# Degrees by TensorE, the end of turn 1 by pairs of graphs, and new orders of all engines

## The chip, the cores and the metric

The kernel runs on the 8 cores of one Trainium2 chip. Each core takes 8 of the 64 graphs and nothing is exchanged. The metric is the device time of the slowest core, in microseconds (us). Engines are named TensorE (PE, with its weight loads as PEld), VectorE (DVE), ScalarE (ACT), GpSimd (POOL) and SyncE (SP).

## What is computed

The input is 64 graphs of 128 nodes with 64 features and a dense 0/1 adjacency matrix with a full diagonal. Four graph layers follow each other, each with a residual and a layer norm over the features:

```
h0 = norm(x  + PNA(x))       # messages q_j: mean, max, min, std over neighbours,
                             # 13 blocks (x, and the four times 1, log-degree, 1/log-degree)
h1 = norm(h0 + adj @ (h0 W) + bias)
h2 = norm(h1 + MLP(h1 + weighted quantiles 0.25/0.5/0.75 of h1 over thinned neighbours))
h3 = norm(h2 + (adj @ h2) / (degree + 1))
```

The degree is the row sum of the adjacency matrix; it scales the mean, the variance and the last layer. The matrix is symmetric. For the third layer a node with more than 10 neighbours drops every second or so (the skips), symmetrically.

## The kernel before, in words

A core works its 8 graphs in two turns of G = 4 graphs, turn 0 and turn 1; two graphs of a turn are a pair (PAIRS = 2). There are no loops on the fast path. Each engine runs an order written out by hand: `TENSOR_ORDER` and `TENSOR_LAST`, `SCALAR_ORDER`, `SCALAR_LAST`, `VECTOR_ORDER`, `VECTOR_LAST`, `GPSIMD_ORDER`. An entry `name:arguments@turn` calls the function of that name in `tensor_steps`, `scalar_steps` and so on; each function waits on semaphores and issues a few instructions. Engines run in order, so an entry that waits holds all that stands behind it. Between the ORDER and the LAST lists all engines wait for `over_c`, a flag that tells whether a general path is needed (it is not for these inputs).

What the entries do, in the order of the data:

- `nb` compares the adjacency with a mask of the diagonal (neighbours, `linkT`); `kc` counts them on TensorE; `gt` compares the counts with thresholds, which lie in the constants `constf`; `lv`, `la`, `pl` and `P` place the nodes by number of neighbours, so that nodes with many stand first, and make the permutation `Pb`. `rk`, `rke` rank the neighbours; `so1`, `k1` sort the ranks' columns (`key1`).
- `h0` makes one-hot matrices for each of 13 neighbour numbers from `key1`; `g0` gathers messages by TensorE in two parts for each graph into one of two PSUM banks, `ring0` and `ring1`, taken in turns, each freed by ScalarE's copy `e0`. `tr` folds the copies to maxima (and minima) on VectorE, for the two halves h = 0 and 1 of the graphs.
- `qp`, `q1`, `q2`, `qo`, `pm`, `pl` make the messages in three bf16 parts; `ng` their negatives; `ss`, `ac`, `asq`, `we`, `rl`, `sd`, `mt`, `mts` mean and deviation.
- `rs` (L1282) sums the rows of a second copy of the adjacency, `adjR`, laid out by rows and brought by a transfer of its own; `f1`, `f2`, `f3` make the factors that depend on the degree.
- `ymx`, `ya`, `yb`, `yc` with ScalarE's `yme`, `yse` and VectorE's `za`, `zb` multiply by the weights; `n0q` squares, `rt:0` takes the root, `nx:0` gives `x1`.
- `b1`, `b1e`, `b2x`, `b2` are the second layer; `b2x` puts the bias and x1 into the bank (x1 by an f32 product with the identity); `n1q`, `rt:1`, `nx:1` give `x2`, and `r1`, `r2` split it into bf16 parts.
- `sk`, `ne`, `dr`, `va`, `vt`, `rk2`, `so2`, `k2`, `h2`, `s2`, `cr`, `sg` thin the neighbours and make the one-hots of the third layer; `g2`, `e2` gather; `so:a-b` runs steps a to b of a sorting network of 66 steps on VectorE; `wr` makes weights of the ranks in the ring, `wg` multiplies by them in three groups (ranks 0 and 1; 2 and 3; the rest), `ax` sums on TensorE.
- `o2e`, `c2`, `c2e`, `c3`, `y2e`, `c4` (with `c4x` for bias and x2) are the MLP, back in the old order of nodes; `n2q`, `rt:2`, `nx:2` give x3; `c6` is the last product, `n3q`, `ep`, `rt:3`, `nx:3` the last norm; `store` sends the turn's result off. Each of them takes the four graphs of a turn at once.
- `wu` is a product of zeros into `ring1` (512 columns), and `kw` two such products into another bank. They compute nothing: they fill TensorE's queue.
- `wc`, `ws`, `bi`, `bs` centre weights and biases, on GpSimd and VectorE.

In the profile nearly all matmuls stand at L471 (`add`) and L474 (`new`), the helpers.

Of the kernel before, what the change touches and what calls it, by code (L numbers as in the profile page):

```python
# [158 lines left out]
class Turn:  # L159
# [31 lines left out]
    o2e@0 c2e@0 y2e@0 n2q@0 rt:2@0 o2e@1 c2e@1 y2e@1 n3q@0 n2q@1 rt:2@1 rt:3@0 n3q@1 rt:3@1"""
VECTOR_ORDER = """
# [1587 lines left out]
```

## Time and profile before

| what | us |
|---|---|
| median of 3 runs (lowest, highest) | 103.12 (102.34, 104.33) |
| the profiled execution's own time | 102.06 |
| its span on the slowest core | 100.2 |
| spans of the 8 cores | 97.9 to 100.2 |
| busy in the span: PE, DVE, ACT, POOL | 85.3, 74.0, 47.8, 25.2 |

The span runs from the first to the last instruction; the execution's own time has 1.9 us around it. Part of PE's busy time is `wu` and `kw`. A busy share is an average over stages: what a change is worth is read where it takes place.

### The profile page before, as it was taken

The numbers are of one execution on the slowest core, as the hardware profiler recorded it, in microseconds if no ns is written. First come the engines' busy times: TensorE is split into PE (matmuls) and PEld (weight loads), VectorE is DVE, ScalarE is ACT, GpSimd is POOL, SyncE is SP. The second block draws the span as 40 slices with busy tenths as digits, with TensorE's granted clock in tenths as the row PEclk, the third lists the DMA queues.
The fourth block names the chain that finished last, engine by engine and source line by source line (L and its number), as shares of the span: only waits on it lengthen the run. The fifth ranks groups of instructions, "written<-read, shape, count | busy, mean of one in ns | idle before, by whom it ended". The sixth has DMA issues, their size and how long they took to land.

```text
span 100.2 us, 1945 instructions; the slowest of 8 cores (97.9 to 100.2 us)
## 1 busy us (share of the span) xinstructions
PE 85.3 (85%) x593; PEld 55.9 (56%) x593; DVE 74.0 (74%) x341; ACT 47.8 (48%) x164; POOL 25.2 (25%) x73
## 2 busy tenths in 40 slices
PE   6926999699989999779999998669999897999820
PEld 2303657454757875545589874234686464887420
DVE  5604599989989894988989999990899999300420
ACT  1400477758999539888751641414201440034540
POOL 5617879877777700000000000000000000000000
PEclk9996699999999999999999999999999999999985
DMA  0879920000000000000000000000000000000011
GB/s 0 143 181 355 287 82 0 0 10 3 0 0 3 0 0 7 0 0 3 0 0 0 7 0 0 0 0 0 3 7 0 0 0 0 0 0 7 0 60 61
DMA packets 2020, 3.05 MB, mean 30 GB/s; under 512 B 499, under 2 KB 1398, under 8 KB 2006
## 3 DMA queue, kind: packets, MB, share of 16 engines
q1 hardware_dynamic: 1712, 2.57, 8.8%
q10 hardware_dynamic: 294, 0.32, 1.5%
q8 instruction: 6, 0.10, 0.4%
q14 instruction: 8, 0.07, 0.2%
HBM read 2.62 MB, written 0.26 MB: 29 GB/s over the span
## 4 chain that ended last, share of the span: by engine, by line
DVE 46%; PE 31%; ACT 8%; DMA 7%; issue 6%; DVEq 0%
DVE hot L1508 8%; PE ring L471 7%; DVE slot L1508 7%; DMA adjT<-adj_cols_dram 7%; DVE slot L1416 6%; PE ring L474 6%; PE rest L471 5%; PE pna L474 4%; PE pna L471 4%; ACT sq L983 3%; DVE hot L1369 3%; PE adj L474 2%; DVE hot L1380 2%; DVE drop L1345 2%; DVE hot L1519 2%
## 5 line engine op out<-in xcount | busy, mean ns | idle before, releaser
L474 PE MATMUL ring<-all_zero 128*128 128x512 bf16 x37 | 12.6, 469 | 1.0 <-DVE all_zero L1288 1.0
L471 PE MATMUL ring<-hot,parts 128*128 128x512 bf16 (+1 forms) x48 | 11.1, 341 | 0.2 <-DVE hot L1369 0.2
L959 ACT ACTIVATE slot<-ring 128x512 f32<-128x512 f32 (+1 forms) x16 | 8.1, 515 | 2.3 <-PE ring L471 2.3
L1416 DVE TENSOR_TENSOR slot<-slot 128x32 f32<-128x32 f32 (+5 forms) x36 | 8.6, 289 | 0.6 <-ACT slot L959 0.2
L1508 DVE TENSOR_TENSOR slot<-slot 128x32 f32<-128x32 f32 (+5 forms) x34 | 8.4, 276 | 0.0
L1508 DVE TENSOR_TENSOR hot<-slot 128x32 f32<-128x32 f32 (+5 forms) x34 | 8.1, 273 | 0.0
L474 PE MATMUL pna<-constb 128*128 128x512 bf16 x30 | 7.6, 379 | 0.0
L474 PEld LDWEIGHTS ring<-all_zero 128*128 128x128 bf16 x37 | 4.1, 123 | 4.6 <-issue 2.9
L1022 ACT ACTIVATE slot<-ring 128x384 f32<-128x384 f32 (+1 forms) x8 | 4.1, 509 | 5.6 <-PE ring L471 5.6
L471 PEld LDWEIGHTS ring<-hot,parts 128*128 128x128 bf16 x48 | 4.5, 98 | 3.2 <-DVE hot L1369 0.8
L474 PE MATMUL ring<-emp,rowsel 128*128 128x384 bf16 (+1 forms) x16 | 5.1, 317 | 1.5 <-issue 1.0
L1468 DVE TENSOR_TENSOR st<-st,rows 128x4 f32<-128x4 f32 x2 | 0.3, 162 | 8.0 <-ACT sq L983 8.0
L1017 ACT ACTIVATE x2T<-rest 128x256 f32<-128x256 f32 x2 | 0.8, 384 | 10.4 <-PE rest L471 10.4
L1508 DVE TENSOR_TENSOR hot<-hot 128x32 f32<-128x32 f32 (+5 forms) x24 | 5.7, 264 | 0.0
L1508 DVE TENSOR_TENSOR slot<-hot 128x32 f32<-128x32 f32 (+5 forms) x22 | 5.4, 266 | 0.0
L474 PE MATMUL ring<-sgnT,table 128*128 128x128 bf16 (+2 forms) x14 | 3.4, 240 | 1.8 <-DVE hot L1519 1.8
L1519 DVE TENSOR_TENSOR hot<-hot,ring 128x256 f32<-128x256 f32 (+2 forms) x8 | 2.6, 344 | 3.0 <-PE ring L471 3.0
L983 ACT ACTIVATE sq<-adj 128x64 f32<-128x64 f32 x16 | 3.4, 225 | 2.9 <-PE adj L471 2.9
L872 ACT ACTIVATE rankT<-rest,constf 128x512 bf16<-128x512 f32 x2 | 1.4, 704 | 6.7 <-PE rest L471 6.7
L474 PEld LDWEIGHTS ring<-sgnT,table 128*128 128x128 bf16 x14 | 1.4, 100 | 5.5 <-issue 3.8
L1380 DVE TENSOR_SCALAR hot<-key 128x512 bf16<-128x512 bf16 (+5 forms) x22 | 4.2, 234 | 0.3
L471 PE MATMUL ring<-hot,rest 128*64 128x384 bf16 (+1 forms) x32 | 4.3, 337 | 0.1
(243 smaller groups left out, 228.9 us busy)
## 6 DMA issues: line engine op xcount, KB each, us to landing
adjT<-adj_cols_dram SPq DMA_DIRECT2D x2, 256.0 KB, 7.0
adjR<-adj_rows_dram SPq DMA_DIRECT2D x1, 512.0 KB, 9.7
weights<-w_rest_dram SPq DMA_DIRECT2D x1, 480.5 KB, 8.9
xT<-x_t_dram SPq DMA_DIRECT2D x2, 128.0 KB, 6.9
out_dram<-xo SPq DMA_DIRECT2D x2, 128.0 KB, 2.7
constb<-consts_b_dram ACTq DMA_DIRECT2D x1, 176.5 KB, 6.9
rowsel<-sel_rows_dram SPq DMA_DIRECT2D x1, 169.0 KB, 9.6
table<-tables_dram SPq DMA_DIRECT2D x1, 160.0 KB, 9.2
```

The lines of the kernel that those rows point to most:

```text
L471: return nc.tensor.matmul(*a, start=False, stop=True, skip_group_check=True, **k)
L474: return nc.tensor.matmul(*a, start=True, stop=True, skip_group_check=True, **k)
L872: A(flat(rankT[t.b][:, :, :]), PZ[t.b][:, :], ACT.Relu, bias=not_member).then_inc(s["rank"], 1)
L959: A(slot0[t.b][:, graph_of(k), lo:hi], ring[fill_at["g0", t.n, 2 * k + j][0]][:, 0:hi - lo], ACT.Copy).then_inc(s["slot0"], 1)
L983: last = A(sq[t.b][:, g, :], z[:, g, :], ACT.Square, accum_out=st[t.b][:, 0, g:g + 1])
L1022: A(slot2[t.b][:, c, lo:hi], ring[fill_at["g2", t.n, 2 * c + j][0]][:, 0:hi - lo], ACT.Copy).then_inc(s["slot2"], 1)
L1345: last = V.scalar_tensor_tensor(out=drop[t.b][:, g, :], in0=near[t.b][:, g, :], scalar=other(g), in1=drop[t.b][:, g, :], op0=ALU.is_equal, ...
L1369: V.tensor_scalar(hot[t.b][:, :, OFF0[k]:OFF0[k] + CAP0[k]], key1[t.b][:, :, 0:CAP0[k]], k + 1.0, None, ALU.is_equal).then_inc(s["hot0"], 1)
L1380: V.tensor_scalar(hot2[t.b][:, :, OFF2[k]:OFF2[k] + CAP2[k]], key2[t.b][:, :, 0:CAP2[k]], k + 1.0, None, ALU.is_equal).then_inc(s["hot2"], 1)
L1416: mark((what, t.n, h), V.tensor_tensor(dst, dst, src, ALU.max))
L1508: mark(("sort", t.n, k), V.tensor_tensor(low if is_min else wire(t, b, 1 - sb_, width), low, high, ALU.min if is_min else ALU.max))
L1519: last = V.tensor_tensor(ranked(t, r), ranked(t, r), w, ALU.mult)
```

## The change

- **Degrees.** The transfer `adj_rows` (512 KB), `adjR` and VectorE's `rs` are gone. `dg` multiplies each graph's `adjT` by a column of ones on TensorE, in f32, into one column of `ring0`; `f1` waits for both turns and copies the eight columns out; the first `g0` waits for that copy (`deg_read`).
- **Thresholds.** `constf` comes in two transfers; the one with thresholds and small constants is second in SyncE's queue, the larger after x of turn 0.
- **x1 by ScalarE.** `b1x` copies x1 into the bank of layer 2; `b2x` adds only the bias to it.
- **Turn 1's last steps by pairs.** `o2e`, `c2`, `c2e`, `c3`, `y2e`, `c4`, `n2q`, `rt:2`, `nx:2`, `c6`, `n3q`, `ep`, `rt:3`, `nx:3` and the store of turn 1 are done for graphs 0 and 1, then 2 and 3. The second pair has banks of its own: `ring0`, `ring1` and turn 0's `PZ`.
- **Weights of ranks.** `wg` waits for the last sorting step that touches its ranks (61, 64 and 65 of 0 to 65) rather than for the last of all.
- **Orders.** All lists but GpSimd's are written anew. `wu` goes from 37 to 21, `kw` from 15 to 16. GpSimd also sets the column of ones.

```diff
 def sync_fast(sp):
     sp.dma_start(adjT[0][:, :, :], adj_cols[:, 0:G, :]).then_inc(adj_in[0], 16)
+    sp.dma_start(constf[:, THR:CF], consts_f[:, THR:CF]).then_inc(thr_in, 16)
     sp.dma_start(xT[0][:, :, :], x_t[:, 0:PAIRS, :]).then_inc(x_in[0], 16)
-    sp.dma_start(constf[:, :], consts_f).then_inc(consts_in, 16)
+    sp.dma_start(constf[:, 0:THR], consts_f[:, 0:THR]).then_inc(consts_in, 16)
...
-    sp.dma_start(adjR[:, :, :], adj_rows).then_inc(rows_in, 16)
...
+def dg(t):
+    pe.wait_ge(adj_in[t.b], 16)
+    pe.wait_ge(made, 1)
+    for g in range(G):
+        last = new(ring[0][:, t.b * G + g:t.b * G + g + 1], adjT[t.b][:, g, :], unit[:, :])
+    last.then_inc(deg_ps, 1)
...
 def g0(t, k, j):
     if k == j == 0:
+        pe.wait_ge(deg_read, 1)
...
-def rs(t):
-    dve.wait_ge(rows_in, 16)
-    mark(("deg", t.n), V.tensor_reduce(counts[:, 1, t.graphs], adjR[:, t.graphs, :], AX.X, ALU.add))
...
 def f1(t):
-    need(("deg", TURNS - 1))
+    dve.wait_ge(deg_ps, TURNS)
     deg = counts[:, 1, :]
+    own(V.tensor_copy(deg, ring[0][:, 0:B]))
+    dve.sem_inc(deg_read, 1)
...
+def b1x(t):
+    act.wait_ge(s["x1"], given(t))
+    A(PA[t.b][:, 0:C], flat(x1[t.b][:, :, :]), ACT.Copy).then_inc(s["x1_in"], 1)
...
 def wg(t, f):
-    need(("sort", t.n, len(steps) - 1))
+    need(("sort", t.n, final_step(f)))
...
+def hidden(t, c):
+    return ring[0] if c == 1 else PQ[t.b]
+def second(t, c):
+    return ring[1] if c == 1 else PZ[t.b]
+def third(t, c):
+    return PZ[0] if c == 1 else PA[t.b]
...
-def c2(t):
-    pe.wait_ge(s["o2T"], given(t))
+def c2(t, c=None):
+    pe.wait_ge(s["o2T"], ready(t, c))
+    own_x = x2T[t.b][:, mine(c), :]
+    n = own_x.shape[1] * N
     for a in range(2):
-        last = new(PQ[t.b][:, C * a:C * a + C], w1t[:, a, :], flat(x2T[t.b][:, :, :]))
+        last = new(hidden(t, c)[:, n * a:n * a + n], w1t[:, a, :], own_x.rearrange("p c n -> p (c n)"))
     last.then_inc(s["hT_ps"], 1)
...
-for n in range(TURNS):
+for n in range(TURNS - 1):
     store(nc.sync, Turn(n))
+for c in range(PAIRS):
+    store(nc.sync, Turn(TURNS - 1), c)
```

The new orders, cut to the places that the prediction speaks of:

```diff
 TENSOR_ORDER
+    ... wu:11@0 rk@0 kc@0 dg@0 lv@0
+    wu:12@0 qp@0 dg@1 so1@0 q1@0 kc@1 rk@1 wu:13@0 wu:14@0 lv@1 q2@0 qp@1 ss@0 va@0 q1@1 g0:0-0@0 rk2@0 ...
+    ... g0:3-0@0 g0:3-1@0 ptr@0 wp@0 mt@0 ss@1 ymx:0@0 ya:0@0 yb:0@0 ymx:1@0 ya:1@0 yb:1@0 g0:0-0@1 ...
+    ... g0:3-1@1 g2:0@0 cr@1 g2:1@0 ptr@1 mt@1 ymx:0@1 ya:0@1 yb:0@1 ymx:1@1 ya:1@1 yb:1@1 yc:0@1 ...
+    ... ax:2@0 c4x@0 c2@0 c4x:0@1 kw:2@1 c3@0 wr:1@1 c4x:1@1 c4@0
 TENSOR_LAST
+    kw:3@1 kw:4@1 kw:5@1 kw:6@1 kw:7@1 kw:8@1 kw:9@1 kw:10@1 wr:2@1 ax:0@1 ax:1@1 ax:2@1 wu:15@0 wu:16@0 c2:0@1
+    c2:1@1 wu:17@0 c3:0@1 c3:1@1 c4:0@1 c4:1@1 c6@0 wu:18@0 wu:19@0 wu:20@0 c6:0@1 c6:1@1
 SCALAR_LAST
+    o2e:0@1 o2e:1@1 c2e:0@1 c2e:1@1 y2e:0@1 rt:2@0 y2e:1@1 n2q:0@1 n2q:1@1 rt:2-0@1 rt:2-1@1 n3q@0 n3q:0@1 rt:3@0
+    n3q:1@1 rt:3-0@1 rt:3-1@1
 VECTOR_ORDER
+    bz@0 nb@0 gt@0 bs@0 cd@0 ol@0 ne@0 la@0 fl@0 pl@0 nb@1 P@0 f1@0 gt@1 cd@1 h0:0-2@0 dr@0 em@0 ng@0 h0:2-13@0 ol@1
+    la@1 ws@0 fl@1 pl@1 P@1 we@0 s2@0 tr:0-0-4@0 ... tr:1-4-10@0 h0:0-8@1 ad:0-4@0 ... zb:1@0 dr@1 nx:0@0 ...
+    ... tr:0-7-10@1 ad:0-4@1 nx:1@0 r1@0 r2@0 h2:10-11@0 h2:0-4@1 s2@1 tr:1-0-7@1 h2:4-6@1 tr:1-7-10@1
+    so:0-54@0 nx:0@1 so:54-66@0 wg:0@0 wg:1@0 nx:1@1 r1@1 r2@1 h2:6-10@1 ck@1 h2:10-11@1 wg:2@0
+    so:0-62@1 wg:0@1 so:62-66@1 wg:1@1 wg:2@1
 VECTOR_LAST
+    nx:2@0 nx:2-0@1 nx:2-1@1 ep@0 ep:0@1 nx:3@0 ep:1@1 nx:3-0@1 nx:3-1@1
```

## Rows read from the trace of the kernel before

**Rows 1.** The spans and granted clocks of the cores, the slowest.

```profile
core 4: 100.2 us, clock 0.968
```

**Rows 2.** Busy time by windows: PE, PEld, DVE, ACT, POOL; then clock, DMA.

```profile
31.00:51.00 20.00, 18.56 (x146) 12.20 (x145) 17.43 (x82) 14.65 (x49) 3.10 (x10) 1.00 0.00 1
...
71.40:84.40 13.00, 12.03 (x81) 7.91 (x80) 12.96 (x70) 2.69 (x12) 0.00 (x0) 1.00 0.01 2
...
7.00:84.40 77.40, 69.49 (x513) 46.03 (x514) 67.50 (x319) 41.60 (x132) 22.14 (x57) 0.98 0.08 26
```

**Rows 3.** The chain that ended last, by engine.

```profile
DVE 46%; PE 31%; ACT 8%; DMA 7%; issue 6%; DVEq 0%
```

**Rows 4.** The timeline of the head: start, length, engine, instruction, idle before.

```profile
8.31 0.24 PE L474 MATMUL adj<-constb,linkT 128*128 128x1 bf16 x4 [2.60 <-DVE linkT L1230]
...
10.88 0.95 PEld L471 LDWEIGHTS pna<-wpre,xT 128*128 128x128 f32 x4
...
15.21 0.97 PEld L474 LDWEIGHTS pna<-QQ,adjT 128*128 128x128 f32 x8
...
16.31 1.26 DVE L1285 TENSOR_REDUCE counts<-adjR 128x4 f32<-128x512 f32 x2
...
20.60 0.82 PE L471 MATMUL ring<-hot,parts 128*128 128x512 bf16 x3 [0.18 <-DVE hot L1369]
```

**Rows 5.** The timeline where turn 1's maxima end.

```profile
48.40 1.13 DVE L1355 SCALAR_TENSOR_TENSOR adjD<-constf,rows,adjT 128x128 f32<-128x128 f32 x4
...
50.53 0.68 DVE L1416 TENSOR_TENSOR slot<-slot 128x64 f32<-128x64 f32 x2
...
50.75 0.92 PE L474 MATMUL adj<-wmm,slot 128*128 128x192 f32 x4
```

**Rows 6.** The timeline between the two sorts.

```profile
65.23 0.42 DVE L1477 TENSOR_TENSOR x<-adj,st 128x256 f32<-128x256 f32 x1
...
67.29 0.23 PE L474 MATMUL ring<-sgnT,table 128*128 128x128 bf16 x1 [0.31 <-DVE hot L1519]
...
70.59 0.47 DVE L1519 TENSOR_TENSOR hot<-hot,ring 128x144 f32<-128x144 f32 x2 [3.04 <-PE ring L471]
```

**Rows 7.** The timeline of turn 1's last steps.

```profile
84.42 0.68 PE L471 MATMUL rest<-slot,constf 128*128 128x256 f32 x2
...
87.48 0.38 ACT L1017 ACTIVATE x2T<-rest 128x256 f32<-128x256 f32 x1 [5.08 <-PE rest L471]
...
87.92 1.13 PE L474 MATMUL pna<-x2T,weights 128*128 128x256 f32 x4
...
89.09 0.69 ACT L1028 ACTIVATE hT<-pna,weights 128x512 f32<-128x512 f32 x1 [1.22 <-PE pna L474]
...
90.16 1.00 PE L474 MATMUL rest<-weights,hT 128*128 128x64 f32 x8
...
91.63 1.10 PE L471 MATMUL adj<-y,PTf 128*128 128x64 f32 x8
...
94.76 1.10 PE L474 MATMUL pna<-x,adjD 128*128 128x64 f32 x8 [0.29 <-DVE x L1477]
...
97.51 0.42 DVE L1477 TENSOR_TENSOR xo<-pna,st 128x256 f32<-128x256 f32 x1
```

**Rows 8.** The two stores, from issue to landing.

```profile
DMA to landing us min/median/max: 2.2/2.7/3.3
```

**Rows 9.** The timeline: ScalarE's copies of 256 columns in a row, one of 128.

```profile
12.35 0.38 ACT L903 ACTIVATE QQ<-pna 128x256 f32<-128x256 f32 x1
...
12.62 0.39 ACT L904 ACTIVATE QQ<-pna 128x256 f32<-128x256 f32 x1
...
35.16 0.27 ACT L976 ACTIVATE zF<-pna 128x128 f32<-128x128 f32 x1
```

**Rows 10.** Windows of the head: PE, PEld, DVE, ACT, POOL, granted clock, DMA.

```profile
8.50:9.00 0.50, 0.50 (x4) 0.17 (x2) 0.41 (x3) 0.00 (x0) 0.40 (x2) 0.50 0.86 299
...
12.00:12.50 0.50, 0.50 (x7) 0.17 (x4) 0.39 (x2) 0.43 (x2) 0.45 (x2) 1.00 0.73 187
```

More of the change, by code:

```diff
@@ L190 @@
+    ac@1 yse:1@0 e0:0-0@1 e0:0-1@1 n0q@0 rt:0@0 asq@1 e0:1-0@1 e0:1-1@1 vt@1 b1x@0 b1e@0 rk2e@1 e0:2-0@1 n1q@0
+    rt:1@0 e0:2-1@1 e0:3-0@1 k2@1 e0:3-1@1 e2:0@0 rl@1 sd@1 sg@1 e2:1@0 pte@1 mts@1 yme:0@1 yse:0@1 yme:1@1 yse:1@1
+    n0q@1 rt:0@1 b1x@1 b1e@1 n1q@1 rt:1@1 e2:0@1 e2:1@1 o2e@0 c2e@0 y2e@0 n2q@0"""
 SCALAR_LAST = """
[L191 removed]
+    o2e:0@1 o2e:1@1 c2e:0@1 c2e:1@1 y2e:0@1 rt:2@0 y2e:1@1 n2q:0@1 n2q:1@1 rt:2-0@1 rt:2-1@1 n3q@0 n3q:0@1 rt:3@0
@@ L335, in adj_kernel, with final_step @@
         far = {}
+        def final_step(f):
+            return max(k for k, (_, a, _, b, _, _, _) in enumerate(steps) if a in WFILLS[f] or b in WFILLS[f])
         def near_end(engine):
@@ L758, in wu, with wv @@
                 new(ring[1][:, :], all_zero[:, :], to_graphs(all_zero[:, :]))
+            def wv(t, k):
+                pe.wait_ge(s["busy"], 1)
+                new(ring[0][:, :], all_zero[:, :], to_graphs(all_zero[:, :]))
             def kw(t, k):
@@ L771, in c2, with c3 @@
                 last.then_inc(s["hT_ps"], 1)
-            def c3(t):
-                pe.wait_ge(s["hT"], given(t))
+            def c3(t, c=None):
+                pe.wait_ge(s["hT"], ready(t, c))
                 if not t.fast:
                     spread_bias(PZ[t.b][:, 0:C], 3, G)
-                for g in range(G):
-                    last = (new if t.fast else add)(cols(PZ[t.b], g, D), hT[t.b][:, g % 2, g // 2, :], raw[:, 2, :])
+                for g in graphs_in(c):
+                    last = (new if t.fast else add)(cols(second(t, c), g, D), hT[t.b][:, g % 2, g // 2, :], raw[:, 2, :])
@@ L794, in c4, with c6 @@
+            def c4(t, c=None):
+                pe.wait_ge(s["y2s"], ready(t, c))
+                for g in graphs_in(c):
+                    last = add(cols(third(t, c), g, D), PTf[t.b][:, g, :], y2[t.b][:, g, :])
                 last.then_inc(s["z2_ps"], 1)
-            def c6(t):
-                pe.wait_ge(s["x3"], given(t))
+            def c6(t, c=None):
+                pe.wait_ge(s["x3"], ready(t, c))
                 if t.fast:
                     pe.wait_ge(s["adjD"], given(t, G))
-                for g in range(G):
-                    last = new(cols(PQ[t.b], g, D), (adjD if t.fast else adjT)[t.b][:, g, :], x3[t.b][:, g, :])
+                for g in graphs_in(c):
+                    last = new(cols(hidden(t, c), g, D), (adjD if t.fast else adjT)[t.b][:, g, :], x3[t.b][:, g, :])
@@ L977, in yse, with square @@
                 last.then_inc(s["ys"], 1)
-            def square(t, z, ready, signal):
-                act.wait_ge(s[ready[0]], ready[1])
-                for g in range(G):
+            def square(t, z, waited, signal, graphs=range(G)):
+                act.wait_ge(s[waited[0]], waited[1])
+                for g in graphs:
                     last = A(sq[t.b][:, g, :], z[:, g, :], ACT.Square, accum_out=st[t.b][:, 0, g:g + 1])
```

201 lines of the change are left out of this document (113 added, 88 removed).

## The prediction

> **What bounds the kernel now.** I read the spans of the cores first: the slowest, core 4, takes 100.2 us at a granted clock of 0.968 [rows 1], and the others follow within 2.3 us, so no core is apart and one trace can be read for all. Then the busy time by stretches [rows 2]. VectorE is busy 17.43 of 20 us in the middle and 12.96 of 13 in the sort of turn 1, where it alone sets the pace; from 7 to 84.4 us it idles 9.9 us in all. From 84.4 us on no engine is full: that is a chain of hand-overs. The chain of waits says the same: VectorE 46%, TensorE 31%, ScalarE 8% [rows 3].
>
> Read in order, there are four stages. The head ends with turn 0's first one-hot product at 20.60 us [rows 4]. The middle ends with turn 1's maxima on VectorE at 51.2 us and is followed by TensorE's message products from 50.75 us [rows 5]. The second layer of turn 1 goes from x2 at 65.23 us to the first step of its sort, for which VectorE sat idle 3.04 us before 70.59 us [rows 6]. The tail begins when the last `ax` product is read at 87.48 us and ends with the last norm at 97.51 + 0.42 = 97.93 us [rows 7]; the store lands 2.2 to 3.3 us after its issue [rows 8].
>
> **The tail, by pairs of graphs.** Today each step waits for all four graphs: 0.38 (`o2e`), 1.13 (`c2`), 0.69 (`c2e`), 1.00 (`c3`), then `y2e`, 1.10 (`c4`), four squares, root, norm, 1.10 (`c6`), four squares, root, norm [rows 7], 97.93 - 87.45 = 10.5 us. Halved, they overlap across engines. Prices of a half: ScalarE 0.27 us for 128 columns, 0.38 for 256, and the next one starts some 0.1 us before the former has ended (0.38 long, 0.27 apart) [rows 9]; VectorE's 0.42 us norm [rows 7] shrinks in the same proportion to 0.29; TensorE half of 1.13, 1.00 and 1.10, less what only the last result takes to show (about 0.15), so 0.5 each. Laid out from 87.45: `o2e` halves end 87.75 and 87.93; `c2` 87.8 to 88.3 to 88.8; `c2e` 88.86 and 89.4; `c3` 89.0 to 89.5 to 90.0; `y2e` 89.92 and, behind turn 0's root, 90.42; `c4` 90.0 to 90.5 to 91.0; squares to 91.67; two roots to 92.1; norms to 92.5 and 92.95. Now turn 0's `c6` stands in the way: it was hidden behind `c2e`, and is put behind `c4` of turn 1, 91.0 to 92.0, with three fills of 0.21 to 92.65, 0.15 us after the first half would be ready. `c6` halves to 93.15 and 93.65, squares to 94.5, the epsilon behind turn 0's norm and root to 95.1, norms to 95.75. That is 2.2 us less. Three stores instead of two: SyncE issues each in about 0.35 us, the one before is 0.45 us ahead, so the queue costs nothing; I leave 0.1 for three transfers that overlap. Bounds: 2.6 less if TensorE's halves cost half the columns alone, 1.3 if nothing on ScalarE overlaps (first rival). **2.1 us off.**
>
> **The last sort.** Weights of ranks 0 and 1 no longer wait for the last four of 66 steps (48, 128, 96 and 16 wide, about 0.85 us by the same shapes), and turn 0's third norm (a reciprocal and 0.42 us) goes behind the last weights. TensorE needs 87.45 - 84.42 = 3.0 us for the three `ax` [rows 7], which a sooner `ax:0` only spreads out. Ahead of it now stand eight `kw` of turn 1 (two matmuls of 0.21 each, 3.4 us) after turn 0's `c4`, where six stood: they end about 0.7 us after the ranks are ready. So `ax` begins 0.3 us sooner, not 0.85, and its last group is bound by TensorE. **0.3 us off**; bounds 0 and 0.8.
>
> **The second layer of turn 1.** `wg:1@0` is put ahead of turn 1's second norm: it delays x2 by 0.66 us against the end of sort 0. In return the second product no longer waits for it (today TensorE starts that at 67.29 [rows 6], some 0.3 us after it has the first one out): 0.3 us back. `h2:6-10@1` leaves the stretch before the sort and goes into the idle 3.04 us: 0.25 back. ScalarE copies x1 into the bank in 0.38 us, beside `b1` (0.6 us on TensorE); it takes an f32 product of 0.43 us from TensorE, of which 0.2 shows since `b2` waits for ScalarE's copy of `b1`, which now stands behind. Together with the delay: **0**, bounds 0.4 either way.
>
> **The head and the middle.** The transfer of 512 KB and two reductions (16.31 us, 1.26 together [rows 4]) go; a copy of 0.25 us comes. `dg` is eight weight loads of 128x128 f32: 0.97 us for eight at full clock, 0.95 for four at the low one [rows 4]. TensorE is idle 2.6 us before 8.31 us [rows 4], its clock is 0.50 from 8.5 us and 1.00 only from 12.0 us [rows 10], so `dg@0` costs 1.9 us and stands ahead of `lv@0`: the levels come 1.1 us later, P@0 some 0.4 to 0.8. Against that the rank product goes first (now at 8.3 us, today behind the count and three fills), the key copy comes ahead of turn 1's ScalarE work, and VectorE has no reductions ahead of the one-hots. Laid out: P@0 13.9, `dg@1` to 14.3, key 15.35, drops to 18.3, one-hots of the first four levels 19.9, so 0.7 us before today's 20.60. The thresholds' own transfer gives nothing: today's comparison waited for the count, not for them; its issue (0.43 us) delays x by as much, and qp has room now, behind `dg@0`. The weights' row sums go from 13.7 to 21.3 us; their centring on GpSimd has 1.5 us less room and `wp` still comes later.
>
> In the middle VectorE's set of work up to turn 1's maxima is the same but for those two reductions. `ad@1` (1.13 us at 48.40 [rows 5]) leaves the place between two folds. I laid the new order out with today's durations: turn 0's maxima 32.9, turn 1's last slot copy 46.1, turn 1's maxima 50.2 instead of 51.2; TensorE, with `g2` and `cr` ahead, starts `ymx` at 50.1 instead of 50.75 and has the same work from there. VectorE idles 1.5 us before turn 0's last fold in this layout, where ScalarE's table load lies. **0.9 us off**; bounds: 0.6 slower (the late levels, nothing recovered) and 2.3 less (of VectorE's 9.9 us of idling [rows 2], 3.0 lie in front of the sort; a better order could use at most about a third of the rest, 2.3).
>
> **The sum.** 2.1 + 0.3 + 0 + 0.9 = 3.3 us. The profiled execution took 102.06 us, 1.9 around its span of 100.2, so 98.8. The three timed runs have a median of 103.12; over all four the middle is 102.7, 0.65 above the profiled one. I forecast **99.4 us**.
>
> **The rivals.**
> First, the halves do not overlap on ScalarE. Five pairs of ScalarE steps lie on the tail; at 0.27 + 0.27 end to end in place of 0.44, and each wait behind turn 0's roots in full, about 0.8 us comes back: 100.2 us. For it: the halves wait for semaphores each; against it: back-to-back ones overlap today [rows 9]. Chance 0.12. The Trainium skill, ScalarE: Activation LUTs, Rules for kernel authors, budgets about 0.3 us for each ACTIVATE and 0.83 ns for an element: an estimate of 0.41 us for 128 columns. The trace has 0.27 and decides; by the page the tail would save 1.3.
>
> Second, the middle gives nothing: the late levels, GpSimd's chain pushed by 1.5 us into the skips of turn 1, or ScalarE's order, each in-order, eat the 0.9. 100.3 us. For it: VectorE is full there and any wait shows; against: its own sum falls by 1.1. Chance 0.2.
>
> Third, slower than before: TensorE's clock falls in the tail. Of 14 fills behind `ax` 6 are left. At the low clock each half step costs twice: `c2` 1.0, `c3` 0.5, `c4` 0.5, turn 0's `c6` and fills 1.6, `c6` 1.0, together 4.6 us more: 104.0 us, against 102.7. It decides if the granted clock reads 0.50 between 88 and 95 us. For it: the clock did fall after the idle before 8.31 us. Against: the longest gap in my layout is under 0.5 us. Chance 0.05. The Trainium skill, TensorE: Matmul & The Clock Gate, What's actually happening, calls the throttled state the default, released by activity; the rows at the head agree (0.50 after idling).
>
> Fourth, the new order packs the middle better than I laid it: 2 us instead of 0.9, 98.3 us. Chance 0.15. The forecast's own case, 98.7 to 100.1, has 0.48.
>
> **How the numbers follow.** What a measurement can tell from no change is about 2%, here 2.05 us off 102.7, so 100.65. Forecast and fourth rival lie below it, 0.63; the first two, at 100.2 and 100.3, lie so near it that any further wait carries them over, and I count a third of their 0.32. Faster 0.74, within 2% 0.21, slower 0.05 with part of the third rival and waits I do not see. The range takes in all but the third: 97.6 (fourth with the tail's better bound half used) to 101.8 (the first two together, and the middle at its bad bound half).
>
> **What would show it.** The last norm should end about 8.3 us after the last `ax` of turn 1, halves of `hT` and `y` copied 0.3 to 0.5 us apart. The first one-hot product near 19.9 us. Turn 1's first message product near 50.1 us. Clock 1.00 from 12 us to the end. Wrong it would be by new waits over 0.5 us on VectorE between 16 and 50 us, above all for skips of turn 1 or rank keys, or by a low clock that outlasts 12 us because `dg@1` has one column for each load.

## The result, and the profile after

The changed kernel takes **98.43 us** (median of 4 runs, 97.42 to 99.18), the kernel before 102.73 beside it (102.06 to 104.33): a ratio of 0.954, interval 0.947 to 0.962. The forecast was 99.4 us in a range of 97.6 to 101.8. Some executions of either kernel are slower on some cores, at a lower clock of TensorE: the ratio leaves them out, the medians do not, and the profiled execution (99.18 us) is one of them.

The page of the profiled execution (99.18 us, 1.7 around its span): the span, the busy times, the chain by engine. It answers to [rows 3]: TensorE has taken VectorE's place as the longest part of the chain.

```profile
span 97.5 us, 1977 instructions; the slowest of 8 cores (93.4 to 97.5 us)
...
PE 84.7 (87%) x595; PEld 58.3 (60%) x598; DVE 74.2 (76%) x345; ACT 48.6 (50%) x171; POOL 24.2 (25%) x74
...
PE 44%; DVE 28%; ACT 9%; DMA 6%; issue 5%; POOL 3%; DVEq 1%; ACTq 0%; POOLq 0%
```

The spans by core, answering to [rows 1]. They lie 4.1 us apart, and the core with the least has the highest clock:

```profile
core 5: 93.4 us, clock 0.999
core 6: 97.5 us, clock 0.947
```

A core's work starts when its first adjacency lands, which differs by 3 us between the cores of one execution in both kernels. So I cut every core's trace at the same events and compare lengths. Link is the end of turn 0's `linkT` on VectorE, g0 the start of the first one-hot product, x1 and x2 the ends of those norms, sort VectorE's first sorting step of turn 1 after x2, ax the end of its last product, end the end of the last `xo`. The middle value of the eight cores of each profile, in us (for `x2 to sort` the middle of the cores without a low clock there, and those with one in a row of their own):

| stretch | before | after | deg_vector | before_pairs | combined |
|---|---|---|---|---|---|
| link to g0 | 12.9 | 11.1 | 13.0 | 13.2 | 10.6 |
| g0 to x1, turn 0 | 20.0 | 20.7 | 20.8 | 20.0 | 20.7 |
| x1, turn 0, to x1, turn 1 | 20.0 | 21.35 | 21.35 | 20.0 | 21.35 |
| x1 to x2, turn 1 | 4.75 | 4.21 | 4.21 | 4.75 | 4.21 |
| x2 to sort | 5.65 | 5.27 | 5.27 | 5.65 | 5.27 |
| the same, clock low (cores) | 7.0 (4) | 6.7 (3) | none | 7.07 (3) | none |
| sort to ax | 16.14 | 15.70 | 15.70 | 16.13 | 15.70 |
| ax to end | 10.48 | 7.93 | 7.93 | 7.93 | 7.93 |

From the third row on all cores of a kernel agree within 0.04 us, but for those in the row with the low clock, so these differences are read from one profile each. The first two rows spread by 2.6 and 0.5 us over the cores of the changed kernel. Before to after the middle values add up to -1.8 + 0.7 + 1.35 - 0.54 - 0.38 - 0.44 - 2.55 = -3.7 us, against 4.3 by the medians of the times; the rest is not accounted for. The time is the slowest core's, and there the two profiles differ by less: the longest span was 100.2 us (core 4) and is 97.5 (core 6).

**The tail** (core 6, timeline: start, length, engine, line, instruction, idle before), answering to [rows 7], and the stores' landing, answering to [rows 8]:

```profile
87.12 0.45 ACT L1078 ACTIVATE x2T<-rest 128x128 f32<-128x128 f32 x2 [6.04 <-PE rest L500]
87.45 0.71 PE L503 MATMUL pna<-x2T,weights 128*128 128x128 f32 x4
88.00 0.61 PE L503 MATMUL ring<-x2T,weights 128*128 128x128 f32 x4
...
88.64 0.47 ACT L1094 ACTIVATE hT<-ring,weights 128x256 f32<-128x256 f32 x1
...
89.42 0.28 ACT L1101 ACTIVATE y<-rest 128x128 f32<-128x128 f32 x1 [0.30 <-PE rest L503]
...
89.87 0.28 ACT L1101 ACTIVATE y<-ring 128x128 f32<-128x128 f32 x1
...
92.67 0.61 PE L503 MATMUL ring<-x,adjD 128*128 128x64 f32 x4
...
94.72 0.29 DVE L1549 TENSOR_TENSOR xo<-ring,st 128x128 f32<-128x128 f32 x1
```

```profile
DMA to landing us min/median/max: 2.0/2.1/2.5
```

TensorE goes from one half to the next almost without a gap while ScalarE copies the other (behind `c2` one fill stands in between); ScalarE's `y` halves start 0.45 us apart.

**The head of a late core** (core 6, same view), answering to [rows 4], and its windows, answering to [rows 10]:

```profile
4.37 1.56 PE L503 MATMUL ring<-all_zero 128*128 128x512 bf16 x4
7.79 0.23 PE L503 MATMUL rest<-constb,linkT 128*128 128x128 bf16 x1 [1.86 <-DVE linkT L1301]
...
8.12 1.19 PE L503 MATMUL ring<-unit,adjT 128*128 128x1 f32 x8
...
11.12 0.37 PE L503 MATMUL pna<-bias_part,ones_row 128*128 128x256 bf16 x1 [1.00 <-POOLq L1230]
...
12.14 1.70 PE L503 MATMUL ring<-unit,adjT 128*128 128x1 f32 x8
13.70 0.59 PE L503 MATMUL adj<-Pb,rankT 128*128 128x128 bf16 x4
...
13.88 0.17 DVE L1366 COPY counts<-ring 128x8 f32<-128x8 f32 x1 [2.51 <-PE ring L503]
```

```profile
10.00:12.00 2.00, 1.00 (x6) 0.91 (x6) 1.36 (x3) 0.00 (x0) 1.54 (x6) 0.50 0.65 166
...
16.00:18.00 2.00, 2.00 (x11) 1.92 (x12) 2.00 (x9) 0.82 (x3) 1.75 (x4) 0.50 0.00 0
```

TensorE is idle 1.86 us, works, is idle 1.00 us more for GpSimd's bias split, and has 0.50 of its clock in the windows from 10 to 18 us. `so1` (13.70) stands behind `dg@1` at 1.70 us, and VectorE, whose `f1` copies the degrees of both turns ahead of the one-hots, waits 2.51 us for `dg@1` (13.88); on core 5 the same copy finds them there. Cores 1, 3, 4 and 6, whose link comes after 7.5 us, are the ones with this long stretch: 11.5 to 12.3 us from link to g0, where the other four take 9.7 to 10.7.

**Turn 1's messages** (core 5, three engines), answering to [rows 5]:

```profile
46.61 0.40 PE L503 MATMUL adj<-constb,Pb 128*128 128x128 bf16 x4
46.85 0.61 PE L637 MATMUL pna<-constf,m 128*128 128x128 f32 x4
47.88 0.56 PE L503 MATMUL adj<-wmm,slot 128*128 128x192 f32 x2 [0.42 <-ACT PTf L951]
...
46.20 0.68 DVE L1485 TENSOR_TENSOR slot<-slot 128x64 f32<-128x64 f32 x2
...
47.14 0.59 ACT L951 ACTIVATE PTf<-adj 128x512 f32<-128x512 f32 x1
```

VectorE's last maxima end at 46.88 us, TensorE's first message product (`ymx:0`) starts 1.00 later. It does not wait for them: it takes the maxima of the other half of the graphs, which ended at 40.25 us (43.28 in the kernel before, where it started at 50.75). It writes the bank that `pte` copies from, and `ptr` (46.61) had to wait behind turn 0's `g2`.

**The second layer** (core 5), answering to [rows 6]: ScalarE's root, VectorE's queue, the idle stretch before the sort.

```profile
60.86 0.30 ACT L1123 ACTIVATE st<-st,constf 128x4 f32<-128x4 f32 x1
...
60.11 0.19 DVE L1581 TENSOR_TENSOR slot<-slot,hot 128x32 f32<-128x32 f32 x1
60.21 0.42 DVE L1592 TENSOR_TENSOR slot<-slot,ring 128x256 f32<-128x256 f32 x1
...
61.54 0.17 DVE L1544 RECIPROCAL st<-st 128x4 f32<-128x4 f32 x1
...
66.72 0.47 DVE L1592 TENSOR_TENSOR hot<-hot,ring 128x144 f32<-128x144 f32 x2 [3.10 <-PE ring L500]
```

VectorE does not stop between turn 0's sort (to 60.30), its weights and the norm of turn 1 (61.54), though the root was there at 61.16: from x1 to x2 turn 1 waits for VectorE's rest of turn 0.

### The profile page after: what moved, and what is told of

The parts are those of the page before. It is cut to its first block, busy times and chain, and to the rows that moved or that the text cites. A ratio compares the mean times of both kernels' runs of the same rounds, so it can differ in the third digit from the quotient of the medians.

```text
span 97.5 us, 1977 instructions; the slowest of 8 cores (93.4 to 97.5 us)
## 1 busy us (share of the span) xinstructions
PE 84.7 (87%) x595; PEld 58.3 (60%) x598; DVE 74.2 (76%) x345; ACT 48.6 (50%) x171; POOL 24.2 (25%) x74
## 3 DMA queue, kind: packets, MB, share of 16 engines
q1 hardware_dynamic: 1856, 2.05, 7.9%
## 4 chain that ended last, share of the span: by engine, by line
PE 44%; DVE 28%; ACT 9%; DMA 6%; issue 5%; POOL 3%; DVEq 1%; ACTq 0%; POOLq 0%
PE ring L500 10%; PE rest L500 8%; PE ring L503 7%; DVE hot L1581 7%; DVE slot L1581 7%; DMA biases_less<-biases_dram 6%; PE pna L503 5%; PE pna L500 5%; DVE slot L1485 4%; PE adj L503 4%; ACT slot L1014 3%; PE adj L500 2%; PE rest L503 2%; DVE hot L1592 2%; ACT sq L1038 2%
## 5 line engine op out<-in xcount | busy, mean ns | idle before, releaser
L500 PE MATMUL ring<-hot,parts 128*128 128x328 bf16 (+1 forms) x46 | 10.6, 339 | 0.1
L1485 DVE TENSOR_TENSOR slot<-slot 128x32 f32<-128x32 f32 (+5 forms) x36 | 9.5, 312 | 0.9 <-ACT slot L1014 0.5
L503 PE MATMUL ring<-all_zero 128*128 128x512 bf16 x21 | 8.4, 540 | 1.0 <-DVE all_zero L1355 1.0
L1581 DVE TENSOR_TENSOR slot<-slot 128x32 f32<-128x32 f32 (+5 forms) x34 | 8.4, 276 | 0.0
L1544 DVE RECIPROCAL st<-st 128x4 f32<-128x4 f32 (+1 forms) x10 | 1.7, 169 | 5.7 <-ACT st L1123 5.7
L1078 ACT ACTIVATE x2T<-rest 128x128 f32<-128x128 f32 (+1 forms) x3 | 0.8, 311 | 10.0 <-PE rest L500 10.0
L503 PEld LDWEIGHTS ring<-all_zero 128*128 128x128 bf16 x21 | 2.6, 137 | 3.9 <-issue 2.7
L503 PEld LDWEIGHTS pna<-constb 128*128 128x128 bf16 x32 | 3.2, 101 | 2.6
L1438 DVE TENSOR_SCALAR hot<-key 128x64 bf16<-128x64 bf16 (+5 forms) x26 | 4.4, 231 | 0.1
L500 PE MATMUL rest<-slot,constf 128*128 128x256 f32 (+2 forms) x20 | 4.2, 326 | 0.2 <-DVE hot L1592 0.2
L1038 ACT ACTIVATE sq<-adj 128x64 f32<-128x64 f32 x14 | 2.9, 223 | 2.6 <-PE adj L500 2.6
```

The costliest lines, as they stand in the source:

```text
L500: return nc.tensor.matmul(*a, start=False, stop=True, skip_group_check=True, **k)
L503: return nc.tensor.matmul(*a, start=True, stop=True, skip_group_check=True, **k)
L1038: last = A(sq[t.b][:, g, :], z[:, g, :], ACT.Square, accum_out=st[t.b][:, 0, g:g + 1])
L1078: A(x2T[t.b][:, mine(c), :], PZ[t.b][:, 0:C].rearrange("p (c n) -> p c n", c=PAIRS)[:, mine(c), :], ACT.Copy).then_inc(s["o2T"], 1)
L1438: V.tensor_scalar(hot[t.b][:, :, OFF0[k]:OFF0[k] + CAP0[k]], key1[t.b][:, :, 0:CAP0[k]], k + 1.0, None, ALU.is_equal).then_inc(s["hot0"], 1)
L1485: mark((what, t.n, h), V.tensor_tensor(dst, dst, src, ALU.max))
```

## The experiments

My theory: the tail's gain is the pairs and stands by itself; the head's is the reductions taken off VectorE; the middle gives it back through TensorE's order; the low clock follows idle stretches of TensorE. Rivals stand in each expectation.

**whole_tail.**

```diff
-STORES = TURNS - 1 + PAIRS
+STORES = TURNS
-    c2:0@1 c2:1@1 wu:17@0 c3:0@1 c3:1@1 c4:0@1 c4:1@1 c6@0 ... c6:0@1 c6:1@1
+    c2@1 wu:17@0 c3@1 c4@1 c6@0 ... c6@1
```

> The changed kernel with turn 1's last steps by four graphs at once again (o2T, the hidden layer, its unfolding, the output and the last norm whole, one store for the turn); the degrees, orders and sort of the changed kernel stay. Theory (the pairs overlap on TensorE, ScalarE and VectorE): from the last ax of turn 1 to its last output value the stretch goes back from 7.9 us to about 10.5 us as before, and the time is 2.4 us above the changed kernel's (98.4 to about 100.8). Rival 1 of the prediction (halves hardly overlap, only TensorE's fill gains): the stretch goes back by 1.3 us, 99.7. Rival: the pairs only move time that another chain bounds anyway: within 0.5 us.

Measured: 101.25 us, ratio to the kernel before 0.984 (0.971 to 0.996); ax to end 10.26 us on seven cores, against 7.93, sort to ax as after. Its timeline, slowest core:

```profile
87.41 1.13 PE L495 MATMUL pna<-x2T,weights 128*128 128x256 f32 x4
...
88.57 0.69 ACT L1083 ACTIVATE hT<-pna,weights 128x512 f32<-128x512 f32 x1 [1.22 <-PE pna L495]
...
89.31 1.10 PE L495 MATMUL rest<-weights,hT 128*128 128x64 f32 x8 [0.56 <-ACT hT L1083]
```

Each engine waits for the other in turn. The pairs are worth 2.33 us within the new orders, 2.55 against the old ones; the first rival (1.3) falls. On one core, 4, the clock fell inside this whole tail, and it took 1.1 us more (sort to end 27.06 us, 25.97 on the others):

```profile
90.00:92.00 2.00, 2.00 (x9) 1.33 (x9) 0.76 (x3) 1.66 (x14) 0.00 (x0) 0.50 0.01 4
```

That is the mechanism of the prediction's third rival, seen where the tail is whole and has 6 of the old 14 fills behind `ax`; with the paired tail ax to end took 7.92 to 7.95 us on all 96 cores profiled.

**before_pairs.**

```diff
 # the kernel before; TensorE's last list is shown, the copies, norms and stores of turn 1 go by pairs with it
-    ... c2@1 c6@0 ... c3@1 ... c4@1 ... c6@1
+    ... c2:0@1 c2:1@1 wu:25@0 c3:0@1 c3:1@1 c4:0@1 c4:1@1 c6@0 ... c6:0@1 c6:1@1
```

> The kernel before with one part of the change: turn 1's last steps by pairs of graphs and the two stores (nx:2@0 behind the sort, and the thresholds' own transfer come with it); degrees by reductions, x1 by TensorE and the old orders elsewhere. Theory (the tail's gain stands by itself): 10.5 us from the last ax to the last output value becomes 7.9, and the whole 2.6 to 3.1 us less than before's, 99.6 to 100.1, ratio about 0.973. Rival (part of the gain needed the new orders): 1.3 us or less, 101.4.

Measured: 100.15 us against 103.55, ratio 0.971 (0.957 to 0.985); 10.48 became 7.93 us, the other stretches behind g0 are before's. The tail needs none of the new orders. This kernel has the thresholds' own transfer too, and its 13.2 us from link to g0, beside 12.9, show no gain from it, as forecast; `nx:2@0` stands behind the sort in it, and sort to ax is 16.14 us as before.

**head_fills.**

```diff
-    ... wu:11@0 rk@0 kc@0 dg@0 lv@0 wu:12@0 qp@0
+    ... wu:11@0 (12 more wu) rk@0 kc@0 dg@0 lv@0 wu:12@0 (6 more wu) qp@0
```

> The changed kernel with 12 more dummy products of TensorE ahead of rk@0 and 6 ahead of qp@0, so that TensorE is busy while it waits for the first adjacency and for GpSimd's bias split. Theory (in the changed kernel the granted clock is low from about 9.5 to 17.5 us on the cores whose adjacency lands late, and each step up to the first one-hot product now hangs on TensorE, the degrees among them): the clock stays at 1.00 on every core, link landing to first one-hot product is 10.7 us on all cores where it was 12.3 on the late ones, the slowest core ends 1.2 to 1.4 us earlier, 97.1. Rival (GpSimd's bias split bounds that stretch at either clock): clock 1.00 but first one-hot product no earlier, 98.4. Rival on the other side: the dummies delay the cores that are ready early by 12 products of about 0.1 us, without effect on the slowest: 98.4 to 98.8.

Measured: 100.09 us against 103.55, ratio 0.969 (0.960 to 0.978). The clock falls on no core before 60 us, as expected, but link to g0 is 11.5 to 13.8 us. The fills cost more than I had written down (core 0):

```profile
3.51 4.68 PE L497 MATMUL ring<-all_zero 128*128 128x512 bf16 x18
8.03 0.22 PE L497 MATMUL rest<-constb,linkT 128*128 128x128 bf16 x1
```

That is 0.26 us each, not 0.1, and they end at 8.19 us, 2.1 behind this core's link (6.08). Idle time was bought off with work that was itself late. With the idle time filled the clock did not fall, but the gain did not come. Nor are long idle stretches the only thing it falls after: on cores 0 and 7 of the changed kernel it fell for some 3 us from 9.4 and 9.8 us on, and ahead of that TensorE had not idled longer than 0.32 us since its first fills.

**deg_vector.**

```diff
+    sp.dma_start(adjR[:, :, :], adj_rows).then_inc(rows_in, 16)
-    ... kc@0 dg@0 lv@0 wu:12@0 qp@0 dg@1 so1@0
+    ... kc@0 lv@0 wu:12@0 qp@0 so1@0
-    ... P@0 f1@0 gt@1 cd@1 h0:0-2@0 dr@0 em@0
+    ... P@0 gt@1 cd@1 h0:0-2@0 dr@0 rs@0 rs@1 f1@0 em@0
```

> The changed kernel with the degrees by VectorE's reductions over a second transfer of the adjacency again: both dg left out, adj_rows loaded, the reductions ahead of f1@0, and ScalarE's logarithm behind the squares of turn 0's attention; all else as in the changed kernel. Theory (the head's gain is the reductions taken off VectorE): from the first adjacency's landing to the first one-hot product 10.7 us goes back to about 12.4 us on a core at full clock; on the late cores at low clock 12.3 stays 12.3; turn 0's first layer ends 1.3 us later at full clock, the whole 0 to 1.3 us slower, 98.4 to 99.7. Rival (the head's gain is in the key and threshold orders, not in the degrees): first one-hot product within 0.4 us of the changed kernel, time the same. Rival (the low clock comes from dg's columns): without dg no core has a low clock before 18 us and the time is up to 1 us shorter.

Measured: 100.23 us against 103.55, without an interval; link to g0 13.0 us against 11.1, and from x1 of turn 0 on everything as after (g0 to x1 takes 21.3 to 21.6 us on the four cores whose clock is low from 17 or 18 us on). VectorE, core 1 (link 5.45 us), where in the changed kernel `emp` follows the drops at 14.07 us on core 5 (link 5.14):

```profile
14.11 1.27 DVE L1343 TENSOR_REDUCE counts<-adjR 128x4 f32<-128x512 f32 x2
...
16.34 0.44 DVE L1421 TENSOR_SCALAR emp<-rowsel,filled 128x840 bf16<-128x840 bf16 x1 [0.25 <-DVE rows L1360]
```

The reductions and the five steps of the factors stand between drops and one-hots; with TensorE's degrees the factors are made while VectorE waits for something else. Two us of the head are the degrees, which is all of its gain. The last rival falls: without any `dg` each of the eight cores still has a low clock somewhere between 8 and 22 us. Another is left: between link and g0 the new order has 3 fills where the old one had 11, and no run changes that alone; head_fills, with 13 to 22 there, had no fall.

**after_again, l2_fills, dg1_first, combined**, on one chip.

```diff
 # l2_fills
-    ... kw:0@1 kw:1@1 g2:0@1
+    ... kw:0@1 kw:1@1 kw:40@1 kw:41@1 kw:42@1 g2:0@1
 # dg1_first
-    ... wu:12@0 qp@0 dg@1 so1@0
+    ... wu:12@0 dg@1 qp@0 so1@0
 # combined: both, and
-    ... wu:11@0 rk@0
+    ... wu:11@0 wu:40@0 wu:41@0 wu:42@0 wu:43@0 wu:44@0 wu:45@0 rk@0
```

> The changed kernel once more, beside three variants of it on the same chip. Ratio to the kernel before 0.95 to 0.96 as first measured. In its stages: 7.93 us from last ax to last output value on every core; 9.5 us from turn 1's first layer to its sort on most cores and 10.9 on those where the granted clock is low about 65 to 68 us; the cores whose first adjacency lands late (7.5 us or later) have a low clock from about 9 to 17 us and need 11.5 to 12.3 us from there to the first one-hot product, the early ones 10.4 to 10.7.

> The changed kernel with six more idle products of 128x512 (three pairs) between turn 1's kw:1 and g2:0, in the two gaps of 0.37 and 0.94 us in which TensorE waits for VectorE's level 2 picks and for x2. Theory (the clock that falls at 64 us on some cores falls for these gaps, since nothing else differs between a core at 1.00 and one at 0.50 there): all eight cores take 9.5 us from x1 of turn 1 to its sort, none 10.9; if the slowest core was one of those with the drop, up to 1.4 us less, otherwise nothing. Rival (the fall comes from something outside, power or a neighbour): as many cores at 10.9 as before. On the other side: if the idle products run late, x2's consumers wait up to 0.1 us.

> The changed kernel with turn 1's degree products moved ahead of qp@0, into the gap of 1.0 us in which TensorE waits for GpSimd's bias split on the late cores. Theory (so1@0 of turn 0 stands behind dg@1 at low clock: 1.7 us between P@0 and the ranks): on the late cores the divisor is there 1.5 to 2 us earlier and first one-hot product 1.2 to 1.7 us earlier (12.3 to 10.7 after the link), the slowest core and so the time 0.7 to 1.5 us less; early cores unchanged within 0.2. Rival (turn 1's adjacency lands too late): qp@0 waits for it and turn 0 gets later by up to 0.5 us on every core. Rival (what is late is P@0 and the key, not TensorE): no change.

> The changed kernel with both edits (dg@1 ahead of qp@0; three more pairs of idle products ahead of g2:0@1) and six dummy products ahead of rk@0, which fill the 1.9 to 3.3 us that TensorE waits for the first adjacency on the late cores. Theory (the clock in the head falls after that gap): clock 1.00 on all cores through the head and the second layer, link to first one-hot product 10.7 us on the late cores; cores with an early adjacency lose up to 1.3 us, of which they have 2 spare; the slowest core ends 1.5 to 2.5 us earlier than in the changed kernel, 96 to 97. Rival (the six fills delay all cores as twelve and six did): the time is no less than the changed kernel's.

Measured, before 102.18: after_again 99.53 us (98.64 to 99.99), ratio 0.975 (0.946 to 1.003); l2_fills 98.55, 0.964 (0.953 to 0.975); dg1_first 99.86, without an interval; combined **97.61** (97.09 to 98.08), 0.959 (0.951 to 0.968). Combined's longest run is shorter than after_again's shortest.

In the second layer three cores of the first profile and one of after_again need 10.8 to 10.9 us from x1 to sort, the others 9.48, with the same instructions. Core 0 of the changed kernel: its idle stretches, then its windows:

```profile
61.20 0.22 PE L503 MATMUL ring<-sgnT,table 128*128 128x128 bf16 x1 [0.37 <-DVE hot L1592]
...
62.41 0.35 PE L500 MATMUL ring<-hot,x 128*64 128x384 bf16 x2 [0.94 <-DVE x L1549]
```

```profile
63.00:64.00 1.00, 0.90 (x14) 0.56 (x14) 0.72 (x7) 0.36 (x1) 0.00 (x0) 1.00 0.00 0
64.00:65.00 1.00, 1.00 (x7) 0.27 (x6) 0.00 (x0) 0.13 (x1) 0.00 (x0) 0.53 0.00 0
```

and core 0 of l2_fills (its x1 is 2.2 us later):

```profile
66.00:68.00 2.00, 2.00 (x29) 1.09 (x27) 0.00 (x0) 1.18 (x3) 0.00 (x0) 1.00 0.00 0
```

With the gaps filled all eight cores take 9.47 to 9.48 us, here and in the three other profiles that have the fills: none of 32 fell. Of the eight profiles without these fills and else with this order, or nearly, 15 of 64 cores fell, though in three of them (deg_vector and the two last below) none. So the gaps very likely let the clock fall, and something else, different by execution, decides whether it does; counted by executions it is five of eight against none of four, which is not proof. The kernel before falls at this place too, on four of its cores (7.0 us from x2 to sort in place of 5.65). By medians the edit is worth 1.0 us; by the intervals it is not separable.

dg1_first gained nothing, and the trace names the rival that I had put second (core 4):

```profile
8.76 1.87 PE L497 MATMUL ring<-unit,adjT 128*128 128x1 f32 x8 [1.23 <-DMA adjT<-adj_cols_dram]
```

Turn 1's adjacency is not there; TensorE idles 1.23 us more, six cores have a low clock in the head (five in after_again), and link to g0 rises to 12.2 us. In combined the six fills stand ahead: no core has the long low stretch, four a short one, and link to g0 is 10.6 us at the middle, 9.7 and 10.1 on the two latest cores (links 7.6 and 7.5). Whether combined would be faster still without the `dg@1` move was not run.

**combined_again and ptr_between**, beside each other, later.

```diff
-    ... g2:0@0 cr@1 g2:1@0 ptr@1 mt@1 ymx:0@1
+    ... g2:0@0 cr@1 g2:1-0@0 ptr@1 g2:1-1@0 ymx:0@1 mt@1
-    ... e2:0@0 rl@1 sd@1 sg@1 e2:1@0 pte@1
+    ... rl@1 sd@1 e2:0@0 sg@1 e2:1-0@0 pte@1 e2:1-1@0
```

> The kernel of the run combined once more, as the base for ptr_between on one chip: ratio to the kernel before 0.955 to 0.965; 7.9 us tail, 15.7 us from the sort's first remaining step to the last ax, 9.48 us of second layer, 10 to 11 us from the link to the first one-hot product, and 42.1 us from there to turn 1's first layer, on every core.

> The kernel of combined with turn 1's permutation products (ptr:1) between the two halves of turn 0's last layer 2 fill, ScalarE's copy of them (pte:1) between the two copies of that fill, ScalarE's rl and sd of turn 1 ahead of e2:0 of turn 0, and ymx:0 of turn 1 ahead of mt of turn 1. Theory (turn 1's message products wait 1.0 us beyond VectorE's last maximum because ptr:1 stands behind g2:1 of turn 0): from first one-hot product to turn 1's first layer 42.1 us becomes 41.2 to 41.5, and the whole 0.6 to 0.9 us less than combined. Rival (VectorE bounds from turn 1's maxima to x2 of turn 1, and the products only wait less): the first layer ends 0.8 us earlier but the second layer takes that much longer, 9.5 to 10.3 us, and the time is the same. Rival on the other side: turn 0's last fill ends 0.4 us later, its sort starts 0.4 us later and all behind it is up to 0.4 us slower.

Measured: combined_again **97.49 us**, ratio 0.952 (0.944 to 0.960), its stretches as expected but for the head: three cores have a low clock for some 7 us there and take 11.5 to 12.1 us from link to g0, three more have one of some 3 us. The six fills make the fall shorter, and do not end it: in the three profiles with them it comes on 14 of 24 cores and lasts 7 us at most, without them in this order (and with `dg`) on 40 of 56, and on 16 of these for some 10 us. ptr_between 98.70, 0.963 (0.954 to 0.971). From turn 0's x1 to turn 1's it took 21.73 us, not 21.35. TensorE, core 0:

```profile
47.40 0.59 PE L493 MATMUL adj<-wmm,slot 128*128 128x192 f32 x2
47.82 0.49 PE L490 MATMUL adj<-wmm,slot 128*128 128x192 f32 x2
48.15 0.60 PE L627 MATMUL pna<-constf,m 128*128 128x128 f32 x4
49.43 0.59 PE L493 MATMUL pna<-bdx,xT 128*128 128x192 f32 x2 [0.69 <-ACT mT L1001]
...
58.18 0.18 DVE L1538 RECIPROCAL st<-st 128x4 f32<-128x4 f32 x1 [0.46 <-ACT st L1117]
```

`ymx` did move: 31.1 us behind g0 where it was 32.0, without a wait. But I had put `mt` behind it, and the next product waits 0.69 us for ScalarE's copy of `mt`'s result: one wait was taken away and another made by the same edit. So the reading of `ptr` holds for `ymx` alone; whether x1 follows with `mt` left first is open. The last rival has the right size (up to 0.4 us) for another reason: turn 0's sort does start 0.2 us later behind g0, but x1 did not wait for it, since VectorE idles 0.46 us for ScalarE's root ahead of the norm (58.18), 0.31 in the changed kernel.

**x1_and_weights and wg1_back.**

```diff
 # x1_and_weights
+    add(PA[t.b][:, 0:C], ident, flat(x1[t.b][:, :, :]))
-    ... so:0-62@1 wg:0@1 so:62-66@1 wg:1@1
+    ... so:0-66@1 wg:0@1 wg:1@1
 # wg1_back
-    ... wg:0@0 wg:1@0 nx:1@1 r1@1 r2@1 h2:6-10@1
+    ... wg:0@0 nx:1@1 r1@1 r2@1 wg:1@0 h2:6-10@1
```

> The changed kernel with two parts undone that show in different stages: x1 put into layer 2's bank by TensorE again (identity product) in place of ScalarE's copy, and the last sort's weighed steps after the whole sort instead of when their own rows are final. Theory: x1 to x2 of turn 1 goes from 4.21 us to 4.4 to 4.7 us where TensorE is on that path, or stays 4.21 where VectorE's sort is what x2 waits for (my reading of the trace: VectorE ends turn 0's sort and two weighed steps 0.4 us after ScalarE has the norm's root, so 4.21 to 4.3); sort to last ax goes back from 15.71 to 15.9 to 16.15 us. Rival for the sort (the 0.44 comes from nx:2@0 moved behind, not from the early weights): it stays 15.71.

> The changed kernel with turn 0's second weighed step (wg:1, two products of 0.33 us) behind turn 1's level 2 picks again, as in the kernel before. Theory (VectorE is the last thing x2 of turn 1 waits for): x1 to x2 falls from 4.21 to 3.8 us, since ScalarE's root is there 0.4 us earlier than VectorE; but TensorE's next fill waits for the bank that wg:1 reads, so x2 to the sort grows from 5.27 to 5.65 or more: the sum stays within 0.3 us of 9.48. Rival (the term of the prediction, 0.66 us late for being ahead of nx:1): the sum falls by 0.66 us.

One execution each. Measured in x1_and_weights: x1 to x2 4.33 us on every core (+0.12), sort to ax 16.14 (+0.44): the whole gain of the last sort is the early weights, and nothing of it the moved norm. The root of the second norm ends 3.64 us behind x1, where it was 3.20: `b1x` brings it 0.44 sooner, and only 0.12 shows, as VectorE is busy until then. In wg1_back: x1 to x2 3.87 (-0.34), x2 to sort 5.84 (+0.57), the sum 9.71 against 9.48. TensorE, core 0:

```profile
63.77 0.23 PE L498 MATMUL ring<-sgnT,table 128*128 128x128 bf16 x1 [0.31 <-DVE hot L1587]
```

The fill waits for the bank that `wg:1` reads. Putting `wg:1` first is a gain of 0.23 us, not a loss of 0.66.

## Why the prediction was right, and where it was not

The time lies in the range, 1.0 us below the forecast (4.3 us off in place of 3.3). That it came so near is in part luck: the second layer gave about what the middle failed to give. The ends of the range do not follow from what they are said to be made of, which comes to 98.05 and 101.4 us; the time lies between these too. Point by point:

- **Tail, 2.1 off: right in its mechanism, too small.** 2.55 measured, near the bound of 2.6. The last half of `c6` starts 5.6 us behind the last ax, where the layout had 5.7; from there to the last norm it takes 2.34 us, not 2.6, and three stores cost nothing. The halves of `y` were to be copied 0.3 to 0.5 us apart, and are at 0.45. The Trainium skill, ScalarE: Activation LUTs, What ACT_TABLE_LOAD costs, gives 186 ns plus 0.83 ns an element for an ACTIVATE with immediate scale and bias and some 93 ns more for each pointer operand: by it, as an estimate, 0.29 us for the half of `y` and 0.49 for that of `hT`; the trace agrees with 0.28 and 0.47. The 0.41 us of the prediction's first rival was the page's price for the form with a pointer; and five pairs of steps at it would leave 0.2 us of the tail's gain (0.82 for 0.44 each), not the 1.3 that stands there.
- **Last sort, 0.3 off: right.** 0.44 measured, all of it from the early weights. `ax:0` starts 0.87 us sooner behind the sort's start (12.24, before 13.11), not 0.3, and as forecast only part of that reaches the last `ax`.
- **Second layer, 0: wrong.** 0.92 off. The step that failed is the sum of this stretch, which has no term for the steps of turn 0's sort that the new order puts ahead of `nx:0@1` (`so:0-54`, in the kernel before `so:0-48`). VectorE was already what x2 waited for, and what it had left of that sort when x1 came fell from 3.4 to 2.35 us (to 62.18 behind 58.76 on core 2 of before, to 60.30 behind 57.95 on core 5 of after), 1.1 us. It is true that `wg:1@0` takes 0.54 of them where 0.66 was put down. But its price was overrated: put back, it shortens x1 to x2 by 0.34 only, since the root is next to come, and lengthens x2 to sort by 0.57, where 0.3 was put down. `b1x` is worth 0.12, not 0.2.
- **Head and middle, 0.9 off: the sum missed by 1.1, both halves in their parts.** The head gave 1.8 at the middle of the cores, not 0.7 (1.0 on the late ones, for which it was laid out): the levels did not come later (link to P@0 is 4.3 us, before 4.9), and on the early cores the factors went into an idle stretch. The middle gave 2.05 back. VectorE ended turn 1's maxima 1.3 us sooner behind the link on core 5 than core 4 of before, as laid out (1.0), but TensorE started `ymx` 0.15 later (42.74 us, before 42.59), not 0.65 sooner, and `ymx` does not take those maxima; from `ymx` to x1 it is 10.1 us in both. From g0 to that x1 TensorE is busy 39.3 us on core 5 where it was 37.8 on core 2 of before: `ss@1`, `q2@1` and `rk2@0` stood ahead of g0 and stand behind it now, so part of what the head gave was only moved. I had laid out TensorE's work by its amount, and not the bank that `ptr`, `pte` and `ymx` share. VectorE's 1.3 us were not lost: they are the sort that was done early, in the line above. So this stretch held the second rival's result, and the next one most of what was missed here. On the late cores it was a loss: link to x1 of turn 1 takes 53.3 to 54.2 us on the four of after, 52.7 and 53.0 on cores 4 and 3 of before.
- **The clock, 1.00 from 12 us on: wrong** on seven of the eight cores: four have the long low stretch, two more a short one to about 13 us, and three fall in the second layer. The sign named for it was seen, its cause (`dg@1` with one column a load) not: deg_vector has a low clock without it, combined lacks the long one with it. In every profile but those with head fills the slowest core is one with a late adjacency and a low clock in the head, or one that falls in the second layer. That one trace can be read for all was wrong from the start: core 4 of before has the fall in the head, and not the one in the second layer that four others have. Before, the low head clock cost nothing that shows (12.4 and 13.0 us from link to g0 on the two cores with it, 12.5 to 14.1 on the others), by my reading since VectorE set that pace; with the degrees on TensorE the long one costs 1 to 2 us (11.5 to 12.3 against 9.7 to 10.7). The third rival, a fall in the tail, did not come in the changed kernel; whole_tail shows that it can.

## What to carry to other kernels

A chain of hand-overs at the end, where no engine is full, is shortened by halves about as much as each engine's own half costs, and one can lay it out step by step from the trace. Where an engine is full, follow the time saved on it to the next place that waits for it; it may come out two stages later, behind an unmoved product of another engine. Work moved to an engine whose clock can fall brings that clock onto the path: look at which cores idle before it, and fill the gap with no more than it holds.
